# Gating each pair of sequences inside the main loop, with the attention heads stored ready to load

**Trace summary.** The page is one execution under the profiler, slowest core; times in us unless marked ns, Lnnn a source line. Parts: engine busy times, 40 slices in busy tenths (PEclk is TensorE's granted clock), DMA queues, the critical chain, the costliest instruction groups (busy, mean ns, idle before and its releaser), DMA issues. The chain is left out here.

```text
span 1398.3 us, 23000 instructions
## 1 busy us (share of the span) xinstructions
PE 1055.6 (75%) x8360; PEld 768.2 (55%) x8360; DVE 719.0 (51%) x1886; ACT 480.4 (34%) x964; POOL 152.5 (11%) x210
## 2 busy tenths in 40 slices
PE   1228968897898898979479888875502999999980
PEld 1124645444665456644346545734502999999980
DVE  5982444664446775366456563444140444444446
ACT  1111423444453443635235552420000333333322
POOL 2960000000000000000000000000044111111110
PEclk8557987999999899999869997965555999999995
DMA  9221020026321034210524300200982111111105
GB/s 235 60 49 53 1 76 16 1 88 79 47 86 43 16 92 106 68 61 1 115 33 80 98 1 1 75 1 0 322 323 80 32 39 39 39 39 32 39 31 180
DMA packets 79532, 97.15 MB, mean 69 GB/s; under 512 B 16368, under 2 KB 66304, under 8 KB 79296
## 3 DMA queue, kind: packets, MB, share of 16 engines
q1 hardware_dynamic: 74176, 80.99, 21.6%
q0 software_dynamic: 4672, 14.57, 3.3%
q10 hardware_dynamic: 576, 0.13, 0.0%
HBM read 68.52 MB, written 27.15 MB: 68 GB/s over the span
## 5 line engine op out<-in xcount | busy, mean ns | idle before, releaser
L1551 DVE TENSOR_REDUCE mx<-scores_ps 128x4 f32<-128x1024 f32 (+1 forms) x160 | 187.0, 1169 | 155.3 <-PE scores_ps L1055 105.6
L1397 ACT ACTIVATE pt<-turned_ps 128x1024 f32<-128x1024 f32 (+1 forms) x160 | 157.9, 987 | 147.0 <-PE turned_ps L1077 100.2
L2011 PEld LDWEIGHTS x_ps<-x_xtT,x_w1s 128*128 128x128 f32 x1248 | 147.6, 194 | 3.6 <-ACT x_xtT L2046 1.6
L2011 PE MATMUL x_ps<-x_xtT,x_w1s 128*128 128x128 f32 x1248 | 148.1, 278 | 1.0 <-ACT x_xtT L2046 1.0
L2023 PE MATMUL x_ps<-x_w,x_hT 128*128 x624 | 141.0, 379 | 0.0
L2023 PEld LDWEIGHTS x_ps<-x_w,x_hT 128*128 128x128 f32 x624 | 115.6, 190 | 14.1
L1067 PE MATMUL turned_ps<-q,k 32*128 32x256 f32 x512 | 70.3, 352 | 51.5 <-DMA k<-heads 21.9
L1067 PEld LDWEIGHTS turned_ps<-q,k 32*128 32x128 f32 x512 | 42.8, 201 | 111.5 <-issue 48.4
L2158 DVE COPY x_w1s<-x_w 128x2048 f32 x39 | 55.6, 1428 | 81.2 <-PE x_ps L2011 65.7
L2061 ACT ACTIVATE x_hT<-x_ps,x_b1c 128x128 f32<-128x128 f32 x312 | 85.1, 383 | 16.3 <-issue 13.2
L1003 POOL COPY vpad<-v 128x64 f32<-128x64 f32 x64 | 13.2, 237 | 710.1 <-PE ps L1116 597.1
(11 more groups left out here) (419 smaller groups left out, 1866.5 us busy)
## 6 DMA issues: line engine op xcount, KB each, us to landing
wexp<-in_L_ffn_w SPq DMA_DIRECT2D x16, 1024.0 KB, 5.3
x_w<-in_L_ffn_W SPq DMA_DIRECT2D x16, 1024.0 KB, 13.6
q<-heads SPq DMA_DIRECT2D x96, 64.0 KB
k<-heads SPq DMA_DIRECT2D x96, 64.0 KB
x_slots<-s_zero POOLq DMA_DIRECT2D x1, 5070.0 KB, 33.8
x_xt<-x_slots SPq DMA_DIRECT2D x39, 130.0 KB, 2.1
ha<-h SPq DMA_DIRECT2D x16, 256.0 KB, 3.0
x_pair<-y_rows SPq DMA_DIRECT2D x4, 1024.0 KB, 9.5
```

The lines of the kernel that those rows point to most:

```text
L1397: sc.activation(pt[v.index // 2 % (PT_RING // 2)][:, :, 0:wide], turned_ps[:, :, 0:wide], ACT.Exp)\
L1551: v.tensor_reduce(mx[:, u.group % 2, 0:blocks, u.n:u.n + 2].rearrange("p b n -> p n b"), scores_ps[:, :, 0:blocks * (P if u.causal else T) ...
L2011: last = mm(ps[2 * (i % 2) + f // KH][:, f % KH * P:(f % KH + 1) * P], w1s[:, i % 2, c, f * P:(f + 1) * P], xtT[:, i % 2, c, :], start=c = ...
```

**Old kernel.**

- three runs: 1393.79 us median, 1384.63 to 1394.34
- profiled execution: 1400.03 us, span 1398.3 us
- TensorE matmuls: 1055.6 us busy, 75% of the span
- VectorE: 719.0 us, 51%
- ScalarE: 480.4 us, 34%
- GpSimd: 152.5 us, 11%
- TensorE in 990 to 1020, 1020 to 1050, 1050 to 1080 us: 19.84, 0.27, 6.99 us busy
- granted clock in the same three: 0.50, 0.50, 0.53
- granted clock, 1080 to 1375 us: 0.98

**Reference program.**

```python
# layer 0, "ffn": attention of 32 heads of 8 channels, then fixed experts
q, k, v = ((xn @ w).reshape(B, S, 32, 8) for w in (wq, wk, wv))
p = softmax(einsum('bqhd,bkhd->bhqk', q, k) / sqrt(8))
o = einsum('bhqk,bkhd->bqhd', p, v).reshape(B, S, D) @ wo + x
...
# layer 1: gated linear attention, layer norm, then a mixture of 8 experts, two per token
gate_scores = softmax(x @ Wg + bg)
h = relu(einsum('btc,ech->bteh', x, W1) + b1)
expert_out = einsum('bteh,ehc->btec', h, W2) + b2
topk_scores, topk_idx = top_k(gate_scores, 2)
top_probs = softmax(topk_scores)
out = sum(take_along_axis(expert_out, topk_idx) * top_probs)
```

**Change tried.** The gate of the mixture (transposes, scores, top two, counts, slots, scatter) moves to the end of Y1b and is done for each pair. Since the counts of later pairs aren't known then, each expert gets a region of 2048 rows in x_slots (16384 rows in all, of 260 numbers); the tiles are fetched from there by an indirect gather on GpSimd. The regions of 17 MB are zeroed in HBM from HBM, half in Y1b of pair 0 and half in that of pair 1. The expert weights are loaded from the start of Y1b of pair 3, into memory that is free by then. The scheduler counts 30 us for the way of the heads through HBM and back. The heads are stored with high and low parts interleaved by 8 rows, the keys once in each order, and loaded 16 partitions at a time.

```diff
@@ Plan: STAGES["Y1b"], needs, schedule
-                (1.75, 1.7, 0, False, "p2_1"), (0, 3, 0, True, ""), (0, 1.8, 0, True, "")],
+                (1.75, 1.7, 0, False, "p2_1"), (0, 3, 0, True, ""), (0, 1.8, 0, True, ""),
+                (.95, .7, .6, True, "gx_t0 gx_t1"), (1.7, 1.2, .6, True, "gs"), (0, 4.5, .5, True, ""),
+                (.4, 5, 0, True, "gc")],
...
+    RESTACK = 30.0
...
-            after("Y2d", p, 12, "X1", p, 0)
+            after("Y2d", p, 12, "X1", p, 0, self.RESTACK)
...
-            after("Y1b", p - 3, 22, self.second(p), p, 6)
+            after("Y1b", p - 3, 26, self.second(p), p, 6)
...
+        after("Y1b", 2, 26, "Y1b", 3, 23)
...
-                ready.append((max(pe_free, ends[side][linked]), -tail[side][k], side))
+                landed = max((done[s, n] + way for s, n, way in needs[side][k] if way > 1), default=0.0)
+                ready.append((max(pe_free, ends[side][linked], landed), -tail[side][k], side))
@@ main loop, sync: heads out and in
-                    sp.dma_start(heads[p, w, h].rearrange("t f n -> f t n"),
-                                 nat[which + part][:, :, :].bitcast(fp32)).then_inc(sg("nat_out"), 16)
+                    for j in range(1 + w):
+                        for t in range(2):
+                            sp.dma_start(heads[p, w + j, t].rearrange("(u h d) n -> h u d n", h=2, d=8)[h ^ j],
+                                         nat[which + part][:, t, :].bitcast(fp32)).then_inc(sg("nat_out"), 16)
...
-                for h, part in enumerate(("_hi", "_lo")):
-                    rows = heads[p, w, h].rearrange("t (a r d) n -> r d (t a) n", a=4, r=4)
-                    for quarter in cn.PARTS[which + part]:
-                        for r in range(4):
-                            at = 32 * r + 8 * quarter
-                            sp.dma_start(dst[at:at + 8, bb, :, :].bitcast(fp32), rows[r, :, :, bb * T:(bb + 1) * T])\
-                                .then_inc(sg(f"heads_in{bb}"), 16)
+                for j in range(2):
+                    rows = heads[p, w + (w & j)].rearrange("t (a r i) n -> r i (t a) n", a=4, r=4)
+                    for r in range(4):
+                        at = 32 * r + 16 * j
+                        sp.dma_start(dst[at:at + 16, bb, :, :].bitcast(fp32), rows[r, :, :, bb * T:(bb + 1) * T])\
+                            .then_inc(sg(f"heads_in{bb}"), 16)
@@ main loop, sync: y1b
-            for bb in range(2):
-                sp.dma_start(x3[p + PAIRS * bb].rearrange("(k p) d -> p k d", p=P),
-                             hb[p % 3][:, 2 * bb:2 * bb + 2, :]).then_inc(sg("x3_out"), 16)
+            if p == PAIRS - 1:
+                sp.wait_ge(sg("h2"), PAIRS)
+                sp.wait_ge(sg("slots"), PAIRS - 1)
+                mixture.load_experts(sp)
@@ main loop, gpsimd: the paddings now woven with
+        def scatter(p):
+            if p == PAIRS - 1:
+                mixture.number_tiles(g)
+            if p < PAIRS // 2:
+                pool.wait_ge(sg("zeros"), 32 * (p + 1))
+            pool.wait_ge(sg("slots"), p + 1)
+            for tb in range(NTB):
+                for k in range(2):
+                    g.indirect_dma_start(out=xs[:, :],
+                                         out_offset=bass.IndirectOffsetOnAxis(gt.slot[:, p, k, tb:tb + 1], 0),
+                                         in_=gt.hbx[p % 3][:, tb, :], in_offset=None).then_inc(sg("scattered"), 16)
@@ main loop, tensor: end of y1b
+            pe.wait_ge(sg("h3"), p + 1)
+            transposes(hb[p % 3], "gx_t", p)
...
+            for tb in range(NTB):
+                for c in range(DC):
+                    last = mm(bank[:, tb * gt.E:(tb + 1) * gt.E], tt[side][:, c, tb * P:(tb + 1) * P], gt.wg[:, c, :],
+                              start=c == 0, stop=c == DC - 1)
...
+            mm(bank[:, 0:n], mask_g[:, :], flat, start=True, stop=True)
+            mm(bank[:, n:2 * n], onesr[:, 0:P], flat, start=True, stop=True).then_inc(sg("y_full_" + side), 1)
@@ main loop, scalar: y1b
+            if p < PAIRS // 2:
+                for q in range(2 * p, 2 * p + 2):
+                    act.dma_start(xs[0:REGIONS, :].rearrange("(e q r) d -> q e r d", e=gt.E, q=PAIRS)[q],
+                                  xs[REGIONS:REGIONS + B * T // PAIRS, :].unsqueeze(0)
+                                  .to_broadcast([gt.E, B * T // PAIRS, gt.DX])).then_inc(sg("zeros"), 16)
@@ mixture, gpsimd (gating, scores and scatter of the mixture are gone)
+            def fetch(i):
+                if i >= XR:
+                    pool.wait_ge(sg("xt_full"), i - XR + 1)
+                    pool.wait_ge(sg("y"), i - XR + 1)
+                g.indirect_dma_start(out=xt[:, i % XR, :], out_offset=None, in_=xs[:, :],
+                                     in_offset=bass.IndirectOffsetOnAxis(mx.source[:, i:i + 1], 0))\
+                    .then_inc(sg(f"xt_in{i % XR}"), 16)
```

More of the change, by code:

```diff
@@ L528, with __init__, sb @@
 PT_RING = 6
+REGIONS = 8 * B * T
+class Gates:
+    E = 8
+    DX = D + 4
+    ROW, FIRST, SHARE, MORE = range(D, D + 4)
+    def __init__(self, nc, ctx, weights_loads, io):
+        def sb(name, shape, dt=fp32):
+            return ctx.enter_context(nc.sbuf_tensor(name, shape, dt))
+        E = self.E
+        self.tt_b = sb("tt_b", [P, DC, TOK])
+        self.hbx = [sb(f"hb{i}", [P, NTB, self.DX]) for i in range(3)]
+        self.lo, self.pr, self.eq, self.oh1, self.oh2, self.both, self.pre = (
+            sb(f"g_{n}", [P, NTB, E]) for n in ("lo", "pr", "eq", "oh1", "oh2", "both", "pre"))
+        self.counts = sb("g_counts", [P, 2, NTB, E])
+        self.run = [sb(f"g_run{i}", [P, E]) for i in range(2)]
+        self.m1, self.m2, self.ix, self.dd = (sb(f"g_{n}", [P, NTB]) for n in ("m1", "m2", "ix", "dd"))
+        self.rank, self.region = sb("g_rank", [P, E]), sb("g_region", [P, E])
+        self.rows = sb("g_rows", [P, PAIRS, 2, 2])
+        self.slotf, self.slot = sb("g_slotf", [P, 2, NTB]), sb("g_slot", [P, PAIRS, 2, NTB], u32)
+        self.wg, self.bg = sb("g_wg", [P, DC, E]), sb("g_bg", [P, E])
+        weights_loads.append((self.wg[:, :, :], io["L1_ffn_Wg"].rearrange("(c p) e -> p c e", p=P)))
+        weights_loads.append((self.bg[:, :], io["L1_ffn_bg"].partition_broadcast(P)))
 class Unit:
@@ L632, in needs, with after @@
         needs = {side: [[] for _ in slots] for side, slots in work.items()}
-        def after(stage, p, k, then, q, n):
+        def after(stage, p, k, then, q, n, way=.1):
             if (stage, p) in self.start and (then, q) in self.start:
-                needs[self.side(then, q)][self.start[then, q] + n].append((self.side(stage, p), self.start[stage, p] + k))
+                needs[self.side(then, q)][self.start[then, q] + n].append((self.side(stage, p), self.start[stage, p] + k, way))
         for p in range(PAIRS):
@@ L671, in schedule @@
                         tail[side][k], moved = best, True
[L672 to L676, removed]
+                    for s, n, way in needs[side][k]:
+                        if tail[s][n] < tail[side][k] + way:
+                            tail[s][n], moved = tail[side][k] + way, True
+        self.order, self.tickets, done = [], [], {}
         at = {side: 0 for side in work}
@@ L685, in schedule @@
                 k = at[side]
-                if k == len(work[side]) or any(at[s] <= n for s, n in needs[side][k]):
+                if k == len(work[side]) or any(at[s] <= n for s, n, _ in needs[side][k]):
                     continue
@@ L707, in schedule @@
             ends[side] = [ends[side][1], max(ends[side][1], end)]
+            done[side, k] = end
             if side != "x":
@@ L764, in done, with main_loop @@
         return self.freed[self.at[name, p]]
-def main_loop(nc, ctx, whole, io, h0, x3, heads, ident, weights, consts):
+def main_loop(nc, ctx, whole, io, h0, xs, heads, ident, weights, consts, gates, claim):
     plan = Plan()
@@ L778, in main_loop @@
     pick, spread, vpad, mx_hl, sd = cn.pick, cn.spread, cn.vpad, cn.mx_hl, cn.sd
[L780 to L787, removed]
+    ha, yb_a = sb("ha", [P, NTB, D]), sb("yb_a", [P, NTB, D])
+    gt = gates
+    tt = {"a": sb("tt_a", [P, DC, TOK]), "b": gt.tt_b}
+    hb = [z[:, :, 0:D] for z in gt.hbx]
     qk0_, v0_ = sb("qk0", [P, 2, DC, TOK]), cn.v0
@@ L796, in main_loop @@
     rc = sb("rc", [P, 8])
+    natural = ExitStack()
+    nat = {k: sb("nat_" + k, [P, 2, TOK], f32r, natural) for k in ("q_hi", "q_lo", "k_hi", "k_lo")}
+    natural.close()
+    g4_a, qs_a, ks_a, vg_a = sb("g4_a", [P, 4, TOK]), sb("qs_a", [P, TOK]), sb("ks_a", [P, TOK]), sb("vg_a", [P, NTB, D])
     early = ExitStack()
@@ L804, in main_loop @@
     b2b = sb("b2b", [P, E_IT, D])
+    heads_out = {k: sb("heads_" + k, [P, NTB, D]) for k in ("X0", "X1")}
+    ob, yb_b = sb("ob", [P, NTB, D]), sb("yb_b", [P, NTB, D])
+    yb = {"a": yb_a, "b": yb_b}
     dr = sb("dr", [P, 2])
[L806 to L809, removed]
```

(237 more changed lines are left out.)

214 lines of the change are left out of this document (45 added, 169 removed).

**Outcome.** The edit saved 2.8% of the run time.

The changed kernel took 1352.41 us (median of four runs, 1348.32 to 1354.58) against 1392.88 us before: 0.972 of it (95% interval 0.9684 to 0.9756), 40.5 us less.

A forecast was written before the change was run, and what follows sets the result against it. TensorE was taken to pace most of the main loop, and a 94.6 us serial chain the stretch before the experts. 1393.8 - 56 (chain) - 17 (wait for keys) + 18 (gates, zeroing) = 1339 us, range 1318 to 1362.

The forecast's parts named there:

- The tail: Serial chain from attention's last layer norm to the first expert matmul: 94.6 us shrinks to 38, saving about 56.
- The wait for keys: TensorE's one 21.9 us wait in the main loop: mostly covered by pair 3's earlier projection and fewer loads, minus 17 us.
- 16 loads in place of 32: Loads of pair 3's heads in the main loop: with the earlier projection, fewer loads cover most of the 21.9 us wait.
- The zeroing: Main loop: zeroing 17 MB in place of 5 adds 3 us.
- the way to a slower kernel: Main loop: zeroing traffic and scatters stall three early pairs' attention units, 25 us each, new stage order loses 10: 1400 us.
- Three gates: Earlier pairs' gates in the main loop: each some 4.5 us of PE and 8 of VectorE, 5 us apiece on the path.

The follow-up runs named there:

- the heads' half alone: Kernel before the change plus only the new head store/load layout and the scheduler's 30 us, gate and zeroing left as before; 1360.57 us (0.9749).
- the order alone: Kernel before plus the new head layout, the scheduler's 30 us and four empty stages per Y1b carrying the gate's estimates, without gate work; 1372.40 us (0.9861).

**Why the total came close, and which terms were off.**

**The main cause.** The changed kernel is 40.5 us faster (1392.88 to 1352.41) because the serial chain between attention's last layer norm and the first expert matmul shrank from 94.6 to 35.8 us, and because pair 3's keys were projected sooner; but the gates, the order that they make and the zeroing in the main loop took the second gain and 18.3 us more. By the profiles, one execution each, from the start of the main loop's first norm to the end of its last:

| step | main loop's length | step's part |
|---|---|---|
| before | 776.8 us | |
| new head layout and 30 us for it in the scheduler, nothing else | 744.6 us | -32.1 |
| plus the order that the gates' estimates make, no gates | 754.8 us | +10.2 |
| plus the gates' work and the zeroing: the changed kernel | 795.0 us | +40.2 |

With the tail's -58.8 and -0.3 for the rest that is -40.8 us, near the -40.5 of the medians. The two halves don't add: the heads' half alone took 1360.57 us, so gating by pair on top of it gave only 8.2 us, 57.2 in the tail against 49.6 at the end of the main loop. Its four runs spread from 1350.95 to 1367.87 us, so that the 8.2 us are not clear of noise. Gating by pair without the heads' half was not run.

**The tail, forecast at 38 us and 56 saved: right.** It measured 35.8 us and 58.8 saved. Transposes and scores took 6.8 us, the gate on four blocks 8.8 and the eight scatters 9.9, where 6, 10 and 10.2 had been estimated. The 11.3 us estimated behind the scatters counted the landing twice, since the 5.9 us taken from the kernel before already hold its 2.4; that stretch measured 10.0 us.

**The wait for keys, forecast at minus 17: the term was mis-sized, by half.** The kernel before had one wait of 21.9 us. With the heads' half alone the wait was gone and the main loop 32.1 us shorter; with the zeroing at the start of the loop, putting the scheduler's 30 us back to 0.1 cost 20.6 us, with a returned wait of only 11.0. Reordering gave more than the wait that the profile named. Of the 10.2 us beyond it with the heads' half alone, about 4 are other waits: TensorE was idle 105.9 us of the loop in place of 131.8. The other 6.1 are the same 4608 matmuls, busy 638.7 us in place of 644.9, at a mean granted clock of 0.89 in place of 0.87; in 680 to 740 us, around the wait, the granted clock was 0.69 before, and in the same 60 us 0.89 with the heads' half alone. That is from one execution of each kernel. The part of the term that rested on 16 loads in place of 32 added nothing: with the zeroing at the start of the loop and the sooner projection, the old layout took the same time as the new, 1384.50 against 1384.18 us, though the loads' issues took 18.1 us in place of 7.4. Whether the quicker loads help where the projection comes late was not tried alone.

**The zeroing, forecast at 3 us on the path: the step that failed.** In the changed kernel its second half, 8.52 MB, was sent at 636.65 us, 0.75 us ahead of pair 3's head store. The store's last four issues took 38.5 us, and TensorE waited 17.7 us. All of it sent at the start of the main loop instead, at 101 us, the zeroing made TensorE wait 45.4 us for the rows of h0 and no time for keys; with its second half in Y1a of pair 1, 9.6 us for expert weights and none for keys. Three places, three victims: the collision is shown. The prediction had named such a stall only as the way to a slower kernel, and put it on the attention units of the early pairs; it fell on pair 3's keys, the very path that the change meant to shorten. That way to slower was also added up wrongly: its prices, three times 25 us and 10 for the order, give 1406 us at the least and not 1400. The zeroing's bytes were counted rightly, but no row stood behind the 3 us, and the sum left out which transfers would share their time.

The Trainium skill, in DMA: Bandwidth & Descriptors, section Queues, rings and completion order, says that each of the DMA engines takes the queues that have work in turn, one whole packet at a time. The trace fits that, though it doesn't show single turns: beside packets of 48 KB the store's small packets crept, and its last four transfers landed 41.5 us after issue, where they took 4.1 us with the zeroing out of the way.

**Three gates, forecast at 5 us each: too low.** The 40.2 us of gates and zeroing are 17.7 us of wait for keys and 22.5 of the rest. With the second half of the zeroing moved, the loop was 32.4 us longer than with the order alone, of which 9.6 us are the wait for weights and 22.8 the rest. The traces place most of that rest. Between the same norms, the changed kernel lost 8.0 us against the order alone in the stretch with pair 0's gate, 6.5 with pair 1's and, to the end of the loop, 5.0 with pair 2's; it lost 3.2 us right after the first half of the zeroing, no more than the 2.8 us that it gained ahead of that, where both kernels do the same. That puts the gates' work at 6.5 to 7.5 us each. To that comes the order, 10.2 us, which the prediction left out of its sum and named, at 10 us, only on the way to a slower kernel: stages with estimates moved other stages, and the loop grew even where the new stages were empty. So a gate cost 10 to 11 us of main loop, not 5.

**The sum.** -58.8 - 32.1 + 50.4 against -56 - 17 + 18: the tail came out near, and there were two misses, of 15.1 and 32.4 us, with opposite signs. The range, 1318 to 1362 us, held 1352.4, and the likeliest time was 13 us too low; that the total was nearer than its terms is luck.

**What to carry to other kernels.**

A bulk transfer that nobody waits for is still on the path if a small transfer that somebody waits for shares its time; look up what is loaded or stored in the tens of microseconds after it is issued. Here ScalarE issued the one and SyncE the other, and they collided all the same. Work moved out of a serial tail into a loop where TensorE is 83% busy (658 of the changed loop's 795 us) isn't hidden: price it at TensorE's time, the stalls of its steps and what it does to the order of the rest. When a change has two halves, run each alone: here one half, alone, gave 33 us where both gave 40.5.

**What the runs showed of the hardware.**

- HBM to HBM, from one contiguous block to others, 8.52 MB went in 176 packets of 48 KB; beside them 256 KB stores landed after 39 to 41.5 us, where the execution's median is 4, and 1 MB loads after 20.7 us where it is 5.3.
- SyncE spent 38.5 us in issuing four transfers beside that copy, which took it 3.2 us without. What held the issues is not shown; the loads that SyncE had to send next waited for them, and 7.5 us more for the store's landing.
- The indirect gather of 128 rows on GpSimd took 1.56 us (median of 39), the scatter of as many rows 0.97 us.
